# Segment sum of a graph layer: one-hot matrices built by three engines from f32 offsets instead of by VectorE alone in bf16, and the operand split moved to VectorE

**Trace summary.** One profiled execution on the slowest core, in us unless ns is written; L12 is line 12 of the kernel. 1 busy time (PEld: TensorE's weight loads), 2 busy tenths in 40 slices (PEclk: granted clock), 3 DMA queues, 4 the chain that ended last, 5 costly groups with the idle time before them and its releaser, 6 DMA issues. The chain is left out here.

```text
span 7236.0 us, 86882 instructions
## 1 busy us (share of the span) xinstructions
PE 4866.8 (67%) x21453; PEld 3480.4 (48%) x21454; DVE 3949.4 (55%) x9373; ACT 2623.8 (36%) x5013; POOL 3190.4 (44%) x3260
## 2 busy tenths in 40 slices
PE   4359475777777778378777652345455555999999
PEld 3237233555555578245554442334333333666566
DVE  4238235988989866312221385456566666444443
ACT  0125003555555533043333321255555553222222
POOL 2650705777777657156666400266666662000000
PEclk8559697988989855589888755677777777999999
DMA  1000247888888866333233206555555553000000
GB/s 49 1 1 22 49 142 233 243 246 242 246 243 246 240 171 166 100 79 81 70 90 84 57 4 210 179 149 144 146 143 147 148 145 111 16 15 15 15 15 10
DMA packets 616647, 852.98 MB, mean 118 GB/s; under 512 B 209748, under 2 KB 419899, under 8 KB 615933
## 3 DMA queue, kind: packets, MB, share of 16 engines
q0 software_dynamic: 159136, 383.90, 20.3%
q1 hardware_dynamic: 322957, 417.20, 18.2%
q10 hardware_dynamic: 134372, 50.10, 2.9%
HBM read 692.86 MB, written 164.80 MB: 119 GB/s over the span
## 5 line engine op out<-in xcount | busy, mean ns | idle before, releaser
L1340 POOL DMA_INDIRECT b_got<-tmp_l_table,b_src x928 | 1002.2, 1080 | 432.9 <-issue 264.8
L2443 POOL DMA_INDIRECT w_got<-tmp_l_table,w_src x928 | 879.0, 947 | 535.1 <-issue 252.4
L3128 POOL DMA_INDIRECT t_got<-tmp_f_table,t_src x672 | 634.0, 943 | 427.7 <-DVE t_sums L3206 224.3
L2692 PE MATMUL w_pa<-w_got,w_hot 128*128 128x264 f32 x1856 | 620.2, 490 | 197.4 <-DVE w_got L2599 105.5
L1586 PE MATMUL b_pk<-b_keys,b_hot_t 128*128 x1856 | 554.5, 451 | 288.1 <-issue 199.1
L1586 PEld LDWEIGHTS b_pk<-b_keys,b_hot_t 128*128 128x128 f32 x1856 | 391.7, 222 | 378.1 <-issue 318.0
L2692 PEld LDWEIGHTS w_pa<-w_got,w_hot 128*128 128x128 f32 x1856 | 423.1, 240 | 310.7 <-issue 218.6
L3596 DVE SCALAR_TENSOR_TENSOR l_accs<-l_po,l_prob,l_accs 128x256 f32 (+1 forms) x392 | 173.5, 480 | 600.5 <-PE l_po L3702 600.5
L3647 ACT ACTIVATE l_h<-l_ph,l_bn 128x896 f32<-128x896 f32 x224 | 245.0, 1096 | 664.0 <-PE l_ph L3692 664.0
L1601 PE MATMUL b_pa<-b_got,b_hot 128*128 128x260 f32 x1856 | 480.7, 405 | 6.2 <-DVE b_acc L1513 2.2
L3250 PE MATMUL t_po<-t_w,t_hid 128*128 128x256 f32 x1568 | 406.8, 408 | 93.6 <-issue 81.6
(11 more groups left out here) (569 smaller groups left out, 9884.3 us busy)
## 6 DMA issues: line engine op xcount, KB each, us to landing
tmp_g_acc<-b_acc SPq DMA_DIRECT2D x232, 260.0 KB
w_spread<-tmp_g_rel_rows SPq DMA_DIRECT2D x232, 256.0 KB
t_spread<-tmp_f_rel_rows SPq DMA_DIRECT2D x170, 256.0 KB
b_spread<-tmp_g_rel_rows SPq DMA_DIRECT2D x116, 256.0 KB
e_attr<-in_edge_attr ACTq DMA_DIRECT2D x103, 256.0 KB
tmp_f_experts<-t_y SPq DMA_DIRECT2D x28, 896.0 KB
y_y<-tmp_f_experts SPq DMA_DIRECT2D x28, 896.0 KB, 10.9
b_got<-tmp_l_table,b_src POOLq DMA_INDIRECT x928
```

Source lines behind the costliest of these rows:

```text
L1340: pool.indirect_dma_start(out=got[:, m % NB, u, :], out_offset=None, in_=T["l0_table"], in_offset=bass.IndirectOffsetOnAxis(ap=src[:, m * ...
L2443: pool.indirect_dma_start(out=got[:, p % 3, u, :], out_offset=None, in_=T["l1_table"], in_offset=bass.IndirectOffsetOnAxis(ap=src[:, p * R ...
L2692: mm = pe.matmul(pa[:, (k * RS + n) % SUMS, 0:WV], hot[:, (k * B4 + b) % 3, u - b * U, :], got[:, k, u, 0:WV], start=(u == 2 * n), stop=(u ...
L3128: pool.indirect_dma_start(out=got[:, g % DEPTH, u, :], out_offset=None, in_=T["f_table"], in_offset=bass.IndirectOffsetOnAxis(ap=src[:, g ...
```

**Starting point.**

| what | us |
|---|---|
| time, median of 3 runs (7218.39 to 7237.9) | 7219.39 |
| the profiled execution's own time | 7237.9 |
| its span | 7236.0 |
| PE / DVE / ACT / POOL busy over the span | 4866.8 / 3949.4 / 2623.8 / 3190.4 |
| all MATMUL of the stage changed here (L2901), first to last start | 4210.1 to 4319.5 |
| last of the 20 scans after them (L2891) ends | 4336.2 |

**Computes.**

```python
alpha = ee / (denom[dst] + 1e-16)
msg = h[src] * alpha[:, :, None]                       # 4 heads x 4 experts = 16 numbers an edge
agg = jax.ops.segment_sum(msg, dst, num_segments=M)
```

**Patch.** The one-hot matrices of a turn are now built in two halves, in another layout (each matrix contiguous, `[DEPTH, U, P]`, where before the 16 matrices were interleaved, `[P, TURN]`). VectorE compares f32 numbers for the first 8 of the 16 matrices. For the other 8, GpSimd subtracts (`apart` = column number minus `rel`), and ScalarE takes the absolute value and then relu(1 - x). The copies that split messages and weights into bf16 parts, done by ScalarE before, are VectorE's, spread over all six turns of a piece, and each waits for the one before it (`link.done`). TensorE waits for VectorE's half, and after 8 matmuls for ScalarE's.

```diff
--- before.py
+++ after.py
@@ -2769,8 +2769,7 @@
     with ExitStack() as ctx:
         s = Scope(nc, ctx, "af")
         rel = s.sb("rel", [P, L.steps])
-        rel16 = s.sb("rel16", [P, L.steps], BF16)
-        number = s.sb("number", [P, P, TURN], BF16)
+        apart = s.sb("apart", [P, 2, 2 * U, P])
         stop_i = s.sb("stop_i", [P, L.stops], I32)
         stop = s.sb("stop", [P, L.stops])
         keep = s.sb("keep", [P, L.stops])
@@ -2779,7 +2778,7 @@
         last_i = s.sb("last_i", [P, 1], I32)
         last = s.sb("last", [1, NODE_TILES], I32)
         parts = s.sb("parts", [P, L.steps, 3, Q], BF16)
-        hot = s.sb("hot", [P, 2, P, TURN], BF16)
+        hot = s.sb("hot", [P, 2, DEPTH, U, P], BF16)
         each = s.sb("each", [P, L.stops, Q])
         pa = s.ps("pa", [P, BANKS, 512])
         loaded = s.sem("loaded")
@@ -2787,9 +2786,11 @@
         last_ready = s.sem("last_ready")
         last_out = s.sem("last_out")
         last_in = s.sem("last_in")
-        left_ready = s.sem("left_ready")
-        part_ready = s.sem("part_ready")
-        hot_ready = s.sem("hot_ready")
+        parts_ready = s.sem("parts_ready")
+        apart_ready = s.sem("apart_ready")
+        apart_abs = s.sem("apart_abs")
+        hot_by_dve = s.sem("hot_by_dve")
+        hot_by_act = s.sem("hot_by_act")
         summed = s.sem("summed")
         taken = s.sem("taken")
         run = s.sem("run")
@@ -2817,41 +2818,70 @@
                                  ).then_inc(placed, 16)
             sp.wait_ge(placed, 16 * NODE_TILES)
 
-        def piece_of(ap, p):
-
-            return ap[:, bass.ds(p * (PIECE * TURN), PIECE * TURN)]
+        @block.gpsimd
+        def _(pool):
+            def make_apart(t, k):
+                at = t % L.turns * TURN + 2 * U
+                pool.wait_ge(summed, t + 1)
+                pool.tensor_tensor(apart[:, k, :, :], K["frow"][:, :].unsqueeze(1).broadcast_to((P, 2 * U, P)),
+                                   rel[:, bass.ds(at, 2 * U)].unsqueeze(2).broadcast_to((P, 2 * U, P)), ALU.subtract).then_inc(apart_ready, 1)
+
+            pool.wait_ge(loaded, 16)
+            make_apart(0, 0)
+            with pool.Fori(0, PIECES) as i:
+                for j in range(PIECE):
+                    make_apart(i * PIECE + j + 1, (j + 1) % 2)
 
         @block.scalar
         def _(act):
-            with act.Fori(0, PIECES) as p:
-                for k in range(3):
-                    act.wait_ge(left_ready, 3 * p + k + 1)
-                    part = piece_of(parts, p)[:, :, k, :]
-                    act.activation(part[:, :, 0:W], piece_of(rows, p), ACT.Copy)
-                    act.activation(part[:, :, W:Q], piece_of(weight, p), ACT.Copy).then_inc(part_ready, 1)
+            def make_hot(t, k):
+                act.wait_ge(apart_ready, t + 1)
+                act.activation(apart[:, k, :, :], apart[:, k, :, :], ACT.Abs).then_inc(apart_abs, 1)
+                act.wait_ge(apart_abs, t + 1)
+                act.activation(hot[:, k, 2:4, :, :].rearrange("p b u e -> p (b u) e"), apart[:, k, :, :], ACT.Relu, scale=-1.0,
+                               bias=K["ones"][:, 0:1]).then_inc(hot_by_act, 1)
+
+            make_hot(0, 0)
+            with act.Fori(0, PIECES) as i:
+                for j in range(PIECE):
+                    make_hot(i * PIECE + j + 1, (j + 1) % 2)
 
         @block.vector
         def _(dve):
             link = Tally(dve, s.sem("dve"))
 
-            def prepare(p, k):
-
-                row, w = piece_of(rows, p), piece_of(weight, p)
-                if k == 0:
+            def prepare(p, j):
+
+                of = bass.ds(p * (PIECE * TURN), PIECE * TURN)
+                row, w = rows[:, of, :], weight[:, of, :]
+                part = [parts[:, of, k, 0:W] for k in range(3)]
+                part_w = [parts[:, of, k, W:Q] for k in range(3)]
+                if j == 0:
                     by_head = row.rearrange("p s (h c) -> p s h c", h=H)
-                    dve.tensor_tensor(by_head, by_head, w.unsqueeze(3).broadcast_to((P, PIECE * TURN, H, C)), ALU.mult
-                                      ).then_inc(left_ready, 1)
+                    link.done(dve.tensor_tensor(by_head, by_head, w.unsqueeze(3).broadcast_to((P, PIECE * TURN, H, C)), ALU.mult))
+                elif j == 1:
+                    link.done(dve.tensor_copy(part[0], row))
+                    link.done(dve.tensor_tensor(row, row, part[0], ALU.subtract))
+                elif j == 2:
+                    link.done(dve.tensor_copy(part[1], row))
+                    link.done(dve.tensor_tensor(row, row, part[1], ALU.subtract))
+                elif j == 3:
+                    dve.tensor_copy(part[2], row)
+                    link.done(dve.tensor_copy(part_w[0], w))
+                elif j == 4:
+                    link.done(dve.tensor_tensor(w, w, part_w[0], ALU.subtract))
+                    link.done(dve.tensor_copy(part_w[1], w))
                 else:
-                    part = piece_of(parts, p)[:, :, k - 1, :]
-                    dve.wait_ge(part_ready, 3 * p + k)
-                    dve.tensor_tensor(row, row, part[:, :, 0:W], ALU.subtract)
-                    dve.tensor_tensor(w, w, part[:, :, W:Q], ALU.subtract).then_inc(left_ready, 1)
+                    link.done(dve.tensor_tensor(w, w, part_w[1], ALU.subtract))
+                    link.done(dve.tensor_copy(part_w[2], w))
+                    dve.sem_inc(parts_ready, 1)
 
             def make_hots(t, k):
                 at = t % L.turns * TURN
                 dve.wait_ge(summed, t + 1)
-                dve.tensor_tensor(hot[:, k, :, :], number[:, :, :], rel16[:, bass.ds(at, TURN)].unsqueeze(1).broadcast_to((P, P, TURN)),
-                                  ALU.is_equal).then_inc(hot_ready, 1)
+                dve.tensor_tensor(hot[:, k, 0:2, :, :].rearrange("p b u e -> p (b u) e"),
+                                  K["frow"][:, :].unsqueeze(1).broadcast_to((P, 2 * U, P)),
+                                  rel[:, bass.ds(at, 2 * U)].unsqueeze(2).broadcast_to((P, 2 * U, P)), ALU.is_equal).then_inc(hot_by_dve, 1)
 
             def take(t, bank):
                 dve.wait_ge(summed, 2 + t + 1)
@@ -2862,18 +2892,15 @@
                 for j in range(PIECE):
                     t = i * PIECE + j
                     make_hots(t + 1, (j + 1) % 2)
-                    if more and j % 2 == 0:
-                        prepare(i + 1, j // 2)
+                    if more:
+                        prepare(i + 1, j)
                     take(t, (at * PIECE + j) % BANKS)
 
             dve.sem_inc(taken, BANKS)
-            prepare(0, 0)
-            link.done(dve.tensor_copy(number[:, :, :], K["frow"][:, :].unsqueeze(2).broadcast_to((P, P, TURN))))
-            prepare(0, 1)
             dve.wait_ge(loaded, 16)
-            link.done(dve.tensor_copy(rel16[:, :], rel[:, :]))
             make_hots(0, 0)
-            prepare(0, 2)
+            for j in range(PIECE):
+                prepare(0, j)
             dve.wait_ge(stops_in, 16)
             link.done(dve.tensor_copy(stop[:, :], stop_i[:, :]))
             dve.memset(keep[:, 0:1], 0.0)
@@ -2882,9 +2909,15 @@
             link.done(dve.tensor_reduce(count[:, :], later[:, :], AX, ALU.add))
             link.done(dve.tensor_scalar(count[:, :], count[:, :], -1.0, float(L.stops - 1), ALU.mult, ALU.add))
             dve.tensor_copy(last_i[:, :], count[:, :]).then_inc(last_ready, 1)
-            with dve.Fori(0, (PIECES - 1) // 2) as i:
+            start = link.here
+            piece(0, 0, True)
+            piece(1, 1, True)
+            per = link.here - start
+            with dve.Fori(0, (PIECES - 3) // 2) as i:
+                link.loop(i, per)
                 for c in range(2):
-                    piece(2 * i + c, c, True)
+                    piece(2 * i + 2 + c, c, True)
+            link.leave((PIECES - 3) // 2)
             piece(PIECES - 1, PIECES - 1, False)
             dve.wait_ge(taken, BANKS + L.turns)
             for q in range(Q):
@@ -2893,12 +2926,14 @@
         @block.tensor
         def _(pe):
             def turn(t, k, bank):
-                pe.wait_ge(hot_ready, t + 1)
+                pe.wait_ge(hot_by_dve, t + 1)
                 pe.wait_ge(taken, t + 1)
                 for h in range(DEPTH):
+                    if h == 2:
+                        pe.wait_ge(hot_by_act, t + 1)
                     for u in range(U):
                         to = h * (U // 2) + u // 2
-                        mm = pe.matmul(pa[:, bank, to * 3 * Q:(to + 1) * 3 * Q], hot[:, k, :, h * U + u],
+                        mm = pe.matmul(pa[:, bank, to * 3 * Q:(to + 1) * 3 * Q], hot[:, k, h, u, :],
                                        parts[:, bass.ds(t * TURN + h * U + u, 1), :, :].rearrange("p a k q -> p (a k q)"),
                                        start=(u % 2 == 0), stop=(u % 2 == 1))
                 mm.then_inc(summed, 1)
@@ -2906,10 +2941,10 @@
             pe.sem_inc(summed, 2)
```

(4 more changed lines are left out.)

**Outcome.** Slower: a run takes 0.98% more time than it did.

| | before | after |
|---|---|---|
| time, median | 7224.52 us (7218.39 to 7237.9, 4 runs) | 7284.38 us (7281.97 to 7305.45, 4 runs) |
| median of all 36 executions of the changed kernel on record without the profiler | | 7295.33 us (7273.36 to 7334.0) |
| ratio, 95% interval | | 1.0098 [1.0073, 1.0124] |
| span of the profiled execution | 7236.0 | 7363.1 (its own time 7364.93) |
| the stage, load of `rel` issued to end of the scans | 4197.05 to 4336.21: 139.2 | 4244.67 to 4470.80: 226.1 |

The changed kernel is slower: by 60 us by the medians of four runs each, and by 0.98%, 71 us, by the ratio. The median of all 36 executions of the changed kernel lies 71 us above that of the kernel before, as the ratio does. The profiled execution of it is the longest of all, and 40 us of its extra length lie outside the stage, so its whole span is not compared here; the stage by itself is.

A forecast was written before the change was run, and what follows sets the result against it. The prediction took VectorE to bound the hop-sum stage. To 7219 us it added 60 (40 for six pieces, 5 for the start, 7 for the last piece, 8 for contention), giving 7279 us, range 7252 to 7325.

The forecast's parts named there:

- VectorE sets the pace of the stage: Hop-sum stage: VectorE is busiest, 16.40 of 17 us, against TensorE 14.25, ScalarE 5.70 and GpSimd not at all.
- halving the comparison wins nothing: VectorE's one-hot comparison: 1024 f32 elements should still take about 1.2 us, as 2048 bf16 elements took 1.22.
- the copies that split the operands: Splitting copies back on VectorE: 3.6 to 6.7 us a piece, plus 1 to 2 of waits; +40 over six pieces.
- the start of the stage: Before the first matmul: the first piece's splitting and the stop bookkeeping now stand ahead of the loop, +5 us.
- the contention between GpSimd and VectorE: Hop-sum stage: GpSimd's subtraction may slow VectorE's two-input operations, for which 8 us were added.
- a chain of its own: GpSimd subtraction, two ScalarE passes, half a turn's matmuls: 7.8 us available; GpSimd sets the pace only above some 4 us.
- the last piece: End of the stage: no longer 1.7 us a turn, it waits for the chain through GpSimd and ScalarE, +7 us.

**Why the prediction came out right, and which of its terms did not.**

The forecast was 60 us slower. By the medians of four runs each the kernel became 60 us slower (7224.5 to 7284.4); the ratio on record, and the median of all 36 executions of the changed kernel (7295.3), say 71. The direction and the engine were right. That the size came out is luck: two errors nearly cancelled. The stage that was changed, which sums the edges' messages in 42 turns of 16 matmuls (six turns are a piece), became 87.0 us longer (139.2 to 226.1) and not 60, and the rest of the program was 16 to 27 us shorter.

The main cause of the slowdown is GpSimd's new subtraction, which holds up VectorE, the engine that sets the pace: with this subtraction cut to an eighth the stage was 46.4 us shorter, and added to the kernel before, with a result that nobody reads, it made the stage 54.3 us longer. The second cause is the copies moved onto VectorE, 35.4 us when moved alone.

**Right: VectorE sets the pace of the stage, and it got more to do.** Before, it was busy 96.9 of 100 us there, TensorE 84.1, ScalarE 33.9 and GpSimd not at all (length; busy PE, PEld, DVE, ACT, POOL; clock; DMA):

```profile
4210.00:4310.00 100.00, 84.10 (x576) 77.83 (x576) 96.85 (x102) 33.91 (x36) 0.00 (x0) 0.50 0.00 0
```

So work taken off ScalarE bought nothing, and work put on VectorE counted in full.

**Right: halving the comparison wins nothing.** 1024 f32 elements take 1215 ns undisturbed, the same as 2048 bf16 elements (1216).

**Right in kind, somewhat high: the copies that split the operands.** The forecast was 3.6 to 6.7 us of copies and 1 to 2 us of waits a piece, so a piece of 23.5 us and +40 us over six pieces. With the copies alone moved, a copy of the messages took 0.95 us and one of the weights 0.36, three of each, 3.9 us; a piece took 20.9 to 22.5 us, before 16.7 to 16.8; the six pieces were 32.2 us longer and the whole stage 35.4.

**Right in size, and partly by luck: the start of the stage.** The first matmul was to come 5 us later, for the first piece's copies and the bookkeeping ahead of it, and came 5.2 us later. But it came only 2.4 us later with the copies alone moved, and 2.2 us later with GpSimd's subtraction cut to an eighth. Some 3 of the 5.2 us are GpSimd holding up VectorE: ahead of the first matmul a multiplication took 3.45 us in place of 1.75, and the first copy 2.54 in place of 0.95.

**Wrong: the contention between GpSimd and VectorE.** This is the largest cause of the slowdown, and the prediction booked 8 us for it. It priced GpSimd's subtraction as a chain of its own that would matter only above 4 us. The subtraction takes 1.9 us undisturbed and 2.5 on average, and in the first six pieces 107.7 of TensorE's 108.4 us of idle time ended with VectorE's work, so the chain never set their pace. What it did was stop VectorE: an operation with two SBUF inputs, or the f32 copy of 1536 elements, that starts while GpSimd's subtraction runs ends only after GpSimd has ended, by its own length less some 0.14 us (comparison 1215 to as much as 2503 ns, a weight subtraction 0.55 to 2.25 us, a copy 0.95 to 2.65). Three measurements give its price. In the changed kernel's trace VectorE's instructions are 51.5 us longer than undisturbed ones. Cutting the subtraction to one matrix of eight shortened the stage from 226.1 to 179.7 us, by 46.4. And the subtraction added to the kernel before, for nobody to read, lengthened its stage from 139.1 to 193.4 us, by 54.3, and its time by 0.72% [0.48%, 0.96%]. The Trainium skill's page "SBUF — State Buffer", section "Who interferes with whom", states this rule for the operations with two inputs: an instruction of VectorE with two SBUF inputs contends with a GpSimd instruction that reads SBUF, and the one that comes second fully blocks until the first is done. The traces agree, in both directions: GpSimd took 3.43 us in place of 1.89 where VectorE had started 0.08 us ahead of it, and the reduction out of PSUM kept its 0.65 us.

**Right in size, with another cause ahead of the one named: the last piece.** +7 us forecast, +6.4 measured for last piece and scans. The piece was to wait for the chain through GpSimd and ScalarE. What sets its pace in the trace is the two engines shutting each other out:

```profile
4446.75 2.34 DVE L2882 TENSOR_TENSOR af_hot<-const_frow,af_rel 128x1024 bf16<-128x1024 f32 x1
...
4448.27 2.58 POOL L2826 TENSOR_TENSOR af_apart<-const_frow,af_rel 128x1024 f32<-128x1024 f32 x1 [0.26 <-PE af_pa L2936]
...
4449.59 2.35 DVE L2882 TENSOR_TENSOR af_hot<-const_frow,af_rel 128x1024 bf16<-128x1024 f32 x1
```

The comparison ends at 4449.09, GpSimd's subtraction 1.76 us after it (4450.85), the next comparison 1.09 us after that (4451.94). One turn takes 2.84 us, as long as the two together, where it took 1.70 before. The chain is not far behind: undisturbed its steps add up to about 5.0 us for two turns (an estimate: 1.89 for the subtraction, 1.06 and 1.15 for ScalarE's passes, 0.58 for 8 matmuls, 0.35 between them), 2.5 us a turn. So it would have cost most of these 6 us by itself.

**Not foreseen: the rest of the kernel.** The stage grew by 87.0 us, the same in two traces on two chips, and the whole kernel by 60 (71 by the ratio) and 68 us (67). So the rest of the program was 16 to 27 us shorter. In the four kernels with only a part of the change it was 3 to 18 us shorter by their ratios (by their medians from 20 shorter to 4 longer), and which part of the change does it is not shown. The cause was not found. Without it the change would have cost about 87 us, and the forecast, which added 60 us in this stage alone, would have been 27 short.

In sum: 87 us in the stage = 52 for the one-hot matrices built in two halves by three engines + 35 for the copies moved onto the busiest engine (each measured alone: 52.2 and 35.4). The 52 are GpSimd holding up VectorE: with these halves as the only change VectorE's comparisons and weight subtractions were 55 us longer than undisturbed ones.

**What to carry to other kernels.**

An idle GpSimd is not free help for a busy VectorE. Before work goes there, ask which of VectorE's operations run at that time and take two SBUF inputs or are f32 copies: each can be held up for nearly the whole length of GpSimd's instruction (here 1.7 of 1.9 us), and a short operation can lose more than a long one (the subtraction of 0.55 us lost up to 1.7, the comparison of 1.22 us up to 1.3). To measure it before building anything on it, add the GpSimd instruction with a result that nobody reads.

The sign of contention in a profile is one and the same operation and shape at two durations (949 and 2389 ns), with nothing in the idle columns, since the wait is booked as busy time.

And a sum that meets the measured time is no proof of its terms; here the stage's own length, 226 against 139 us, told what the total hid.

**What the runs showed of the hardware.**

- GpSimd's f32 subtraction of 128x1024 with both inputs repeated from smaller tiles took 1.89 us at the least, and of 128x128 0.40 us.
- VectorE's copy of f32 to bf16 ran at 1536 elements in 0.95 us where GpSimd was idle; its output lies in runs of 16 at strides of 60 elements.
- TensorE loads a one-hot matrix faster when it lies contiguous. At the same granted clock of 0.50 (1.2 GHz), a load took 143 ns (median) from columns 16 elements apart and 105 ns contiguous, and the 16 matmuls of a turn in the last piece 1.20 and 0.98 us. In the first six pieces it made no difference: there the 16 loads of a turn span 2.2 us in both layouts.

The last piece before and after, from the two timelines:

```profile
4313.44 1.21 PE L2901 MATMUL af_pa<-af_parts,af_hot 128*128 128x60 bf16 x16 [0.51 <-DVE af_hot L2853]
```

```profile
4440.65 0.98 PE L2936 MATMUL af_pa<-af_parts,af_hot 128*128 128x60 bf16 x16 [1.10 <-DVE af_hot L2882]
```
